# DMAs of the row maxima: from SyncE's queue to ScalarE's

**Profiler page.** The page is one execution under the profiler, slowest core; times in us unless marked ns, Lnnn a source line. Parts: engine busy times, 40 slices in busy tenths (PEclk is TensorE's granted clock), DMA queues, the critical chain, the costliest instruction groups (busy, mean ns, idle before and its releaser), DMA issues.

```text
span 1393.3 us, 25005 instructions
## 1 busy us (share of the span) xinstructions
PE 1306.3 (94%) x8744; PEld 639.0 (46%) x8744; DVE 1016.9 (73%) x3176; ACT 821.0 (59%) x1226; POOL 322.5 (23%) x307
## 2 busy tenths in 40 slices
PE   5679989999999999999999999999999999999996
PEld 4124335443554445544454435544355444544455
DVE  3777767876877778777787767787778777878724
ACT  4127756667547576566666665475755667645660
POOL 1300520126001360016301251013600145010202
PEclk9679989999999999999999999999999999999999
DMA  4770386508662195614665077631866238550141
GB/s 107 171 122 32 86 154 132 120 2 152 148 150 71 51 165 126 141 40 99 141 150 103 29 135 165 130 93 41 158 142 123 59 77 146 122 117 32 18 125 43
DMA packets 100220, 146.80 MB, mean 105 GB/s; under 512 B 18051, under 2 KB 55619, under 8 KB 100095
## 3 DMA queue, kind: packets, MB, share of 16 engines
q1 hardware_dynamic: 100095, 145.20, 49.1%
HBM read 101.26 MB, written 34.62 MB: 98 GB/s over the span
## 4 chain that ended last, share of the span: by engine, by line
PE 70%; DVE 15%; ACT 5%; issue 4%; DMA 2%; SPq 2%; POOL 1%; ACTq 0%; DVEq 0%; POOLq 0%
PE u L1332 16%; PE sm L1299 15%; PE st L1316 13%; DVE sm L949 5%; PE sm L1230 4%; PE sm L1272 4%; PE sm L1251 4%; PE sm L1277 4%; PE st L1314 3%; DVE mx L953 3%; PE sm L1227 2%; PE sm L1223 2%; PE sm L1234 2%; ACT prob L847 1%; ACT xn L824 1%
## 5 line engine op out<-in xcount | busy, mean ns | idle before, releaser
L847 ACT ACTIVATE prob<-st 128x1024 f32<-128x1024 f32 (+3 forms) x768 | 584.8, 811 | 324.1 <-PE st L1316 321.0
L949 DVE CUSTOM_DVE_ANT_0 sm<-sm,mask_qk 128x128 f32<-128x128 f32 (+3 forms) x1024 | 480.7, 513 | 166.8 <-PE sm L1299 162.9
L1299 PE MATMUL sm<-ks,qs 96*128 96x512 bf16 (+3 forms) x1536 | 451.6, 337 | 27.4 <-DVE mx L949 10.4
L1316 PE MATMUL st<-qs,ks 99*128 99x512 bf16 (+3 forms) x1536 | 408.5, 329 | 1.8 <-ACT prob L847 1.1
L953 DVE TENSOR_REDUCE mx<-sm 128x1 f32<-128x512 f32 x512 | 333.2, 685 | 56.9 <-PE sm L1299 54.5
L1332 PE MATMUL u<-prob,vs 128*32 128x512 f32 (+3 forms) x3072 | 328.7, 501 | 8.7 <-ACT us L835 8.3
L1299 PEld LDWEIGHTS sm<-ks,qs 96*128 96x128 bf16 x1536 | 139.7, 98 | 296.1 <-issue 80.0
L1314 PE MATMUL st<-mask_kq,ident_b 128*128 128x128 bf16 x1024 | 205.7, 221 | 17.1 <-DMA qs<-mrow 12.1
L1316 PEld LDWEIGHTS st<-qs,ks 99*128 99x128 bf16 x1536 | 148.5, 99 | 120.9 <-ACT prob L847 20.2
L688 POOL TENSOR_TENSOR rstd<-var,half 128x8 f32<-128x8 f32 x15 | 24.6, 1642 | 591.7 <-DVE var L934 591.7
L949 DVE DVE_READ_ACCUMULATOR2_ANT mx<- 128x1 f32 x1024 | 142.6, 139 | 0.0
(11 more groups left out here) (139 smaller groups left out, 998.7 us busy)
## 6 DMA issues: line engine op xcount, KB each, us to landing
qs<-parts_scratch SPq DMA_DIRECT2D x186, 128.0 KB, 4.7
ks<-parts_scratch SPq DMA_DIRECT2D x186, 128.0 KB, 7.3
parts_scratch<-parts SPq DMA_DIRECT2D x30, 768.0 KB, 5.9
w<-L_ffn_W_dram SPq DMA_DIRECT2D x16, 1024.0 KB, 5.4
uc<-us SPq DMA_DIRECT2D x124, 64.0 KB, 2.4
xa<-L_attn_x_dram SPq DMA_DIRECT2D x7, 1024.0 KB, 5.7
w<-L_attn_x_dram SPq DMA_DIRECT2D x7, 1024.0 KB, 6.2
w<-inv_scratch SPq DMA_DIRECT2D x14, 512.0 KB
```

The costliest lines, as they stand in the source:

```text
L847: nc.scalar.activation(prob[:, n % 2, 2 * pair:2 * pair + 2, q0:NQ], st[:, pair, :, q0:NQ], ACT.Exp, scale=SCALE).then_inc(s["exped"], 1)
L949: last = nc.vector.tensor_tensor_reduce(out=scores, in0=scores, in1=mask_qk[:, NQ - w:NQ], scale=1.0, scalar=LOWEST, op0=ALU.add, op1=ALU. ...
L1299: last = mm(bank[:, j * w:(j + 1) * w], qs[0:ROWS, h, qb * P:(qb + 1) * P], ks[0:ROWS, h, k0:k0 + w], start=True, stop=True)
L1316: last = mm(st[:, pair, j, q0:NQ], ks[:, h, kb * P:(kb + 1) * P], qs[:, h, qh * NQ + q0:(qh + 1) * NQ], start=not diagonal, stop=True, ski ...
```

**Old kernel.**

- time, median of 3 (range): 1393.76 us (1392.14 to 1395.7)
- profiled execution, its own time: 1394.97 us
- span of its profile: 1393.3 us
- TensorE busy: 1306.3 us, 94%
- VectorE busy: 1016.9 us, 73%
- ScalarE busy: 821.0 us, 59%
- GpSimd busy: 322.5 us, 23%
- DMA, share of 16 engines' span: 49.1% in SyncE's queue
- granted TensorE clock, mean: 0.971

**Computes.**

```python
h = _layernorm(x, axis=-1) * (1 + ca) + sa
# attention: c_q = h @ W_dq; Q = c_q @ W_uq; c_kv = h @ W_dkv; K = c_kv @ W_uk; V = c_kv @ W_uv
scores = jnp.einsum('bqhd,bkhd->bhqk', Q, K) / math.sqrt(D_K)
scores = jnp.where(causal, scores, -jnp.inf)
attn = jax.nn.softmax(scores, axis=-1)
out = jnp.einsum('bhqk,bkhd->bqhd', attn, V).reshape(Bx, Sx, N_HEADS * D_K)
x = x + ga * (out @ W_o)
h = _layernorm(x, axis=-1) * (1 + cb) + sb
h1 = jnp.einsum('gmh,goh->gmo', hg, W1) + b1[:, None, :]   # hg: h by batch
h2 = jnp.einsum('gmo,gho->gmh', h1, W2) + b2[:, None, :]
x = x + gb * h2
```

**Patch.** The function that issues the three DMAs of a group's rows moves from SyncE's program to ScalarE's, unchanged but for the engine. In SyncE's program it stood at four places of a batch, between loads and stores; in ScalarE's it stands in slot 10 of the 12 slots of the group before (`NST - LEAD + 1`), after that slot's exponentials and its task, before the normalisation and the eviction of `u`. The first group of all is issued after the prologue's tasks.

```diff
@@ SyncE
-            def max_rows(b, g):
-
-                sp.wait_ge(s["m_split_step"], (b * G + g) * 4 + 4)
-                h0 = g % G * GH
-                for i in range(3):
-                    sp.dma_start(qs[ROWS + i:ROWS + i + 1, h0:h0 + GH, :], mrow[:, g % 2, i, :])\
-                      .then_inc(s["m_loaded"], 16)
-
@@ SyncE, iteration
                     inverses(b - 1)
-                max_rows(b, 1)
                 load_w2(b)
-                max_rows(b, 2)
                 if pre:
                     store_parts(b + 1, 0)
...
                     store_parts(b + 1, 1)
-                max_rows(b, 3)
                 load_b1(b, phase, post)
...
                     invert_piece(2)
-                if pre:
-                    max_rows(b, G)
@@ SyncE, ahead of the batches
-            max_rows(0, 0)
             each_batch(iteration)
@@ ScalarE
+            def max_rows(b, g):
+
+                act.wait_ge(s["m_split_step"], (b * G + g) * 4 + 4)
+                h0 = g % G * GH
+                for i in range(3):
+                    nc.scalar.dma_start(qs[ROWS + i:ROWS + i + 1, h0:h0 + GH, :], mrow[:, g % 2, i, :])\
+                      .then_inc(s["m_loaded"], 16)
+
@@ ScalarE, iteration
                             task_out(phase, b, task, b + {"pre": 1, "att": 0, "post": -1}[kind])
 
+                    if n == NST - LEAD + 1 and (g + 1 < G or pre):
+                        max_rows(b, g + 1)
                     if pre:
                         normalised(0, b + 1, slot)
@@ ScalarE, ahead of the batches
                 task_out(prologue, 0, task, 0)
+            max_rows(0, 0)
             each_batch(iteration)
```

**Forecast.** The prediction took TensorE to bound the kernel, waiting for the row DMAs at each group's first score. Later issue was to cost 45 us over eight batches, less a third for catching up: +30 us, so 1424 us, range 1398 to 1446 us.

**Outcome.** Slower: a run takes 2.2% more time than it did.

| | before | changed |
|---|---|---|
| time, median of 4 (range) | 1393.32 us (1392.14 to 1395.7) | 1424.91 us (1421.87 to 1425.95) |
| span of the profile | 1393.3 us | 1423.2 us |
| TensorE busy | 1306.3 us | 1307.2 us |
| mean granted clock | 0.971 | 0.975 |

The changed kernel is slower: the ratio of the times is 1.0221, with a 95% interval of 1.0206 to 1.0235.

The account below looks back on a forecast made before the run.

Parts of the forecast that it names:

- TensorE waits for the rows at the first score of a group, so their landing is on the path: At each group's first score, TensorE waits until the three row DMAs of that group's maxima have landed.
- No other engine can send the rows earlier than SyncE did: SyncE's queue stood 545.9 us on VectorE's maxima at 32 issues, so the DMAs left as soon as VectorE finished.
- The issue slips by 3.1 us at the group start near 640 us, by 2 us elsewhere: ScalarE issues after the side task: 640.47 against SyncE's 637.34; estimated 2 us where the side task is one activation.
- where 1.1 were forecast: Near 640 us the last row lands near 643.6, TensorE wanted its first score at 642.52: about 1.1 us stall.
- TensorE already waited at 16 of the boundaries, and there the slip counts in full: At 16 group boundaries TensorE already waited, 28.3 us in all, so the issue's whole slip adds to the time there.
- The 28.3 us: TensorE's total wait at 16 group boundaries before the change, as the prediction read it from the profile.
- The forecast of 45 us at the starts: Per batch two boundaries at about 2 us and two at about 0.8 us: 5.6 us, over eight batches 45 us.
- ScalarE's 1.8 us of issuing fall inside the same stall: ScalarE's 1.78 us for three issues fall inside TensorE's stall for the rows, with nothing added for them.
- The freed queue brings nothing and costs nothing: Bulk transfers behind the rows on SyncE's queue start earlier, but wait for producers and are needed later: given nothing.
- A third comes back, since VectorE and ScalarE catch up in the stalls: Other short TensorE waits shrink as VectorE and ScalarE catch up: a third off the 45 us, leaving +30 us.
- The other side, a faster landing on a queue of its own: Without bulk loads in the queue most of the 28.3 us vanish: 1372 us; faster by over 0.3% had chance 0.12.

**Why the prediction was right in time, and where its steps failed.**

The main cause of the loss: ScalarE issues the three DMAs of a group's maxima (the rows) behind the side task of slot 10, for whose matmul it has to wait. So the rows leave 1.1 to 2.1 us after the moment at which SyncE used to send them (in the median of groups 1, 3, 0 and 2: 1.1, 1.2, 2.0 and 2.1 us), and the 1.8 us that ScalarE spends on three issues fall between the side task and the exponentials of slot 11, which TensorE needs next. With the issue moved ahead of the side task, and nothing else changed, the kernel took 1406.14 us, 0.9% more than the kernel before in the same runs (1394.54 us), where the changed kernel took 1424.91 us, 2.2% more than the kernel before in its runs (1393.32 us).

- *TensorE waits for the rows at the first score of a group, so their landing is on the path.* This held: all 29.0 us of TensorE's added idle time stand in front of score matmuls and of the matmuls that weigh the values, and the starts of the groups lost 30.1 us, as much as the span grew (30.0).
- *No other engine can send the rows earlier than SyncE did.* Held: SyncE's wait of 545.9 us on VectorE's maxima was a queue that stood ready, not a queue that was late.
- *The issue slips by 3.1 us at the group start near 640 us, by 2 us elsewhere.* Too large. At that start it slipped by 2.1 us, and the start lost 0.5 us where 1.1 were forecast. In the changed kernel's trace the first issue started at 655.13 us, when the first of the side task's two activations had just started (655.08), and not after the second had ended (656.16). The prediction let the issue wait for the end of the activations; here ScalarE's DMA issue didn't wait for that. Over all starts the slip was 1.1 to 2.1 us.
- *TensorE already waited at 16 of the boundaries, and there the slip counts in full.* This failed. The 28.3 us were the sum of a wait of the weight loads and a wait of the matmuls, most of it in the prologue, the first batches and the last: from 440 to 1240 us, over 19 group starts, the rows ended only 2.8 and 1.3 us of waits. So most starts had slack: the rows had landed 0.1, 0.6, 0.7 and 2.1 us ahead of the first score (in the median of groups 1, 3, 0 and 2), and of the slip only what lies above this can count. The forecast of 45 us at the starts was mis-sized by this and by the slip: they lost 30.1 us.
- *ScalarE's 1.8 us of issuing fall inside the same stall.* True of the sum, since the rows come late at the same starts, but misleading as to the cause. With SyncE issuing on time and ScalarE issuing, at the place of the change, three DMAs that nobody waits for, the kernel took 1418.37 us; with SyncE issuing, but held until ScalarE reached that place, 1418.03 us; without either, 1394.54 us. Either is enough for most of the loss.
- *The freed queue brings nothing and costs nothing.* The gain was nil, as said; the cost was not. The load of the bias used to be issued after the rows of group 3, and now goes out beside them: they landed 2.7 us after the end of the last issue in place of 1.3 us (medians). With that load and the store of the projections held back the starts lost 10.7 us less, though the time fell only from 1424.91 to 1421.03 us, within the overlap of the intervals. The Trainium skill, "DMA: Bandwidth & Descriptors", section "Issuing engines are not separate DMA queues", says that DMAs of different issuers run on the same 16 engines and interleave, so that a second issuer saves only issue time. The trace agrees: a queue of their own did not keep the rows clear of the load (2.7 against 1.3 us).
- *A third comes back, since VectorE and ScalarE catch up in the stalls.* This failed: the time between the starts and in the tail fell by 3.3 us, not by 15, and the prologue grew by 3.2 us. The predicted 1424 us were met by luck: a sum that was 15 us too large at the starts was cut by 15 us that never came back.
- *The other side, a faster landing on a queue of its own:* it did not happen. From the start of the issue, the median landing stayed at 1.9 us and the longest grew from 6.6 to 8.2 us.

Still open are some 12 us: with the issue ahead of the side task and the bulk transfers held the kernel took 1402.32 us, against 1390.47 us before in the same runs. Its trace is 8.5 us longer than that of the kernel before. Of these, 6.0 us stand at group 1, where the exponentials of slot 11 still come 0.84 us late (median), and 3.7 us in the prologue, where the rows of the first group of all landed 8.4 us after the end of the last issue, in place of 5.2 us. The prologue lost 2.2 to 3.7 us in every kernel in which ScalarE issues the rows, and nothing in the two in which SyncE does; what delays that landing was not tried. The rest was not traced to a cause.

**What to carry to other kernels.**

A DMA issue moved to a compute engine takes its place in that engine's order. Here it left only when the work ahead of it had started, and the work behind it waited 1.8 us for the three issues. So look for the idle time of that engine in the profile and put the issue there, ahead of the work it is idle for. Before you call a queue blocked, read what its long wait is for: SyncE's, which stood on the producer of the rows, sent them at the first possible moment, and its wait even kept a load out of their way. Where two routes to one point are late by much the same amount, undoing either alone shows little (here 1418 us in place of 1425), and adding either alone shows most of the loss (1418 us in place of 1394.5): test both ways.

**What the runs showed of the hardware.**

- Three DMA issues of a 32 x 128 bf16 tile each take 1.8 us of the issuing engine, on ScalarE (611 ns each, median) as on SyncE (590 ns), and in the changed kernel no activation behind them started in that time: at one start the exponentials of slot 11 began 0.1 us after the third issue had ended (741.84 against 741.73 us). From the end of the last issue to landing it was 1.3 us in the median of the kernel before, so that here the issuing was the longer part.
- In these traces ScalarE's DMA issue didn't wait for the activation ahead of it to end: at 739.85 us it started 0.01 us after a side task of 0.60 us had started.
